# A three-layer relational graph convolution: dense ranges of targets per layer, rectifying apart from the products, and the places for count chunks

## The chip, the cores and the metric

The program runs on one NeuronCore of one Trainium2 chip. The metric is the device time of one launch in microseconds, as the median of several runs. Below, PE is TensorE (PEld its weight loads), DVE is VectorE, ACT is ScalarE, POOL is GpSimd and SP is SyncE, which here only issues DMAs. Times inside an execution are in microseconds from the start of the profiled span.

## The reference, cut to what matters

There are 6250 nodes of 128 features and 100,000 edges, sorted by target. Targets are drawn as `6250 * uniform ** 2`, so low nodes get many edges and high nodes few; sources and the four edge types are uniform.

```python
def _rgcn_conv(x, edge_index, edge_type, W, root, bias):
    src, dst = (edge_index[0], edge_index[1])
    x_src = x[src]
    out = x @ root + bias
    for r in range(N_REL):
        mask = (edge_type == r).astype(x.dtype)
        s = jax.ops.segment_sum(x_src * mask[:, None], dst, num_segments=N_NODES)
        c = jax.ops.segment_sum(mask, dst, num_segments=N_NODES)
        mean = s / jnp.maximum(c, 1.0)[:, None]
        out = out + mean @ W[r]
    return out
for l in range(N_LAYERS - 1):
    x = jax.nn.relu(_rgcn_conv(x, edge_index, edge_type, weights[l], roots[l], biases[l]))
x = _rgcn_conv(x, edge_index, edge_type, weights[-1], roots[-1], biases[-1])
# and outside: layernorm(x_in + x)
```

## The kernel before, in words

**Two ways to sum edges.** Edges are cut in groups of 512 (four tiles of 128). A *sparse* group is gathered: POOL issues one indirect DMA for each tile (`gather`, L771), which fetches the 128 rows `x @ W[r]` of the tile's edges from the table `ytab` into a ring with places for nine groups; DVE builds a weighted one-hot matrix `S` for each tile (`build`, L1412), and PE multiplies and adds up the four tiles (L934). A *dense* range covers at most 116 neighbouring targets with many edges. For it the kernel keeps a matrix of edge counts, all 6250 sources by 4 x 128 (type, target), cut in 49 blocks of 128 sources; PE multiplies each block with the node features, which are split in two float32r parts `xs` (L1017, two products a block, 25 pieces of two blocks a range). There are eleven ranges to be had, and `WINDOWS = (5, 11, 11)` says how many each of the three layers (0, 1 and 2) takes densely. The edges of the others are gathered.

**Built and loaded ranges.** The counts are the same in every layer. The layer that uses a range first *builds* them: bins (`P`, PE L986 and L988 out of DVE's L1443 to L1447), one-hot matrices on DVE (L1462, L1463), their product on PE (L1033), a copy out of PSUM by ACT to `afull` (L1145), a copy to float16 in `aring` (L1149), and a store to `a_dram`. A later layer *loads* them: SP brings chunks of four blocks (512 KB) from `a_dram` to `aring`, which has `AS = 2` places, and ACT widens each of a chunk's two pieces to `afull` (L1095), which has six places. A place of `aring` is free when both pieces of its chunk have been widened. Layer 0 builds five ranges, layer 1 loads these and builds six, layer 2 loads all eleven. A range's last product is followed by a multiplication with the mean's weights on DVE (`F`, L1565) and four small products (`G`, L960); a range in the same PSUM bank as the one ahead of it waits for that one's `F`.

**Between layers.** When all sums of a block of 128 nodes are added (`A`, DVE L1434), it is rectified on DVE (L1552) and multiplied by the next layer's weights on PE (L811, L816, L817), copied out by ACT (L1048 to L1053) and stored by SP to `ytab` and `hrows`. All of this is one item `E` of the plan: 49 for layer 0 and 49 for layer 1. Layer 2 has items `L` (last transposes, layer norm, output) in their place. A layer starts with its thirteen `X` items: SP loads four blocks of features to `xst`, which has `XS = 3` places, and ACT (L1125) and DVE (L1557) split them. POOL begins a layer's gathers when the last `ytab` rows are stored.

**What sets the order.** `schedule` writes one list of items for each layer by walking a small model of the engines: a sparse group `S` is placed when the model has gathered it, a dense item when it is due, with `pace` stretching the dense items over the time that the gathers take. Each engine then goes through this list in order and waits on semaphores. So PE, DVE, ACT and SP keep the plan's order, whatever the real times are; POOL issues all gathers in order and waits only for a free place in the ring (`s_pe`).

Of the kernel before, what the change touches and what calls it, by code (L numbers as in the profile page):

```python
# [108 lines left out]
def schedule(pl, R, first):  # L109
# [26 lines left out]
    for li in range(NL):  # L136
# [8 lines left out]
        dense = []  # L145
# [63 lines left out]
        while True:  # L209
# [13 lines left out]
            full = pl.NB if m == NS else min(pl.need[sparse[m - 1]], pl.NB) if m > 1 else 0  # L223
            nx = dense[0] if dense else None
            x_done = not any(it[0] == "X" for it in dense)
            if free and n < len(arrive) and arrive[n] <= pe:
                dve = max(dve, pe - 6) + 0.26 * ntile[n] + 0.35
                pe = max(pe, dve - 4) + 0.22 * ntile[n] + 0.1
                eaten.append(pe + 0.3)
                summed(("S", n))  # L230
            elif x_done and li < NL - 1 and done < full:
                items.append(("E", done))
                done += 1
                pe += 1.4
                act = max(act, pe) + 1.4
            elif li == NL - 1 and x_done and done < full and (full - done >= 4 or full == pl.NB):
                take = min(4, full - done)
                items.append(("L", tuple(range(done, done + take))))
                done += take
                pe += 0.9  # L240
            elif late and added[1] == W and full >= KH:
                if li < NL - 1:
                    items.append(("E", late.pop(0)))
                    pe += 1.4
                    act = max(act, pe) + 1.4
                else:
                    items += [("L", tuple(late[a:a + 4])) for a in range(0, len(late), 4)]
                    pe += 0.25 * len(late)
                    late = []
            elif nx and (free or nx[0] != "G") and (nx[0] != "C" or li or n >= min(first, NS)) and (n == NS or (nx[0] == "X" and not li) or due <= pe):  # L250
                dense.pop(0)
                if nx[0] == "G":
# [9 lines left out]
            elif n < NS or dense:  # L262
                if not free:
                    pe = batches[0][-1][1] + LAG + 0.1
                elif n < len(arrive) and arrive[n] > pe:
                    pe = min(arrive[n], max(due, pe + 0.1)) if nx else arrive[n]
                elif not step_pool():
                    assert nx
                    pe = due
            elif late or done < pl.NB:  # L270
                raise AssertionError
            else:
                break
# [5 lines left out]
def rgcn_kernel(nc, x, src, dst, typ, weights, roots, biases, c_ident, c_iota, c_tri, c_col, c_need,  # L279
# [110 lines left out]
    with ctx:  # L390
# [1008 lines left out]
        def dve_fast(e):  # L1399
# [128 lines left out]
            for li, items in enumerate(layers):  # L1528
                for pos, it in enumerate(items):
# [46 lines left out]
        def step(who, fn, dma=False):  # L1576
            steps.append((who, fn, dma))

        def loop(n, body):
            outer = list(steps)  # L1580
            steps.clear()
            body()
            inner = list(steps)
            steps[:] = outer
            steps.append(("loop", n, inner))
            assert inner[0][0] == "DVE"
            step("DVE", lambda e, i: e.memset(g_junk[:], 0.0))

        g_idx, g_sidx = sb("g_idx", [P, 1], I32), sb("g_sidx", [P, 1], I32)
        g_key, g_pri, g_mul = sb("g_key", [P, 1]), sb("g_pri", [P, 1]), sb("g_mul", [P, 1])  # L1590
        g_f, g_t, g_w = sb("g_f", [P, 1]), sb("g_t", [P, 1]), sb("g_w", [P, 1])
        g_junk = sb("g_junk", [1, 1])
# [4 lines left out]
        def dve(fn):  # L1597
            step("DVE", fn)

        def equal_keys(limit, dump):  # L1600


            dve(lambda e, i: e.tensor_scalar(g_kb, iota[:], 0.0, g_key[:, 0:1], ALU.mult, ALU.add))
            step("PE", lambda e, i: e.transpose(psT[1][:, 0:P], g_kb, ident[:]))
            dve(lambda e, i: e.tensor_scalar(g_m, psT[1][:, 0:P], g_key[:, 0:1], None, ALU.is_equal))
            dve(lambda e, i: e.tensor_tensor(g_ml, g_m, lower, ALU.mult))
            dve(lambda e, i: e.tensor_reduce(g_pri[:], g_ml, AX.X, ALU.add))
            dve(lambda e, i: e.tensor_scalar(g_f[:], g_pri[:], 0.0, None, ALU.is_equal))
            dve(lambda e, i: e.scalar_tensor_tensor(g_f[:], g_key[:], float(limit), g_f[:], ALU.is_lt, ALU.mult))
            dve(lambda e, i: e.scalar_tensor_tensor(g_t[:], g_key[:], dumpc[:, dump:dump + 1], g_f[:], ALU.subtract, ALU.mult))  # L1610
            dve(lambda e, i: e.tensor_tensor(g_sidx[:], g_t[:], dumpc[:, dump:dump + 1], ALU.add))

        def count_tile():
            dve(lambda e, i: e.tensor_copy(g_key[:], keyc[:, bass.ds(i, 1)]))
            equal_keys(NK, 1)
            dve(lambda e, i: e.tensor_reduce(g_mul[:], g_m, AX.X, ALU.add))
            step("POOL", lambda e, i: e.indirect_dma_start(
                cnt_dram, bass.IndirectOffsetOnAxis(ap=g_sidx[:, 0:1], axis=0), g_mul[:], None,
                compute_op=ALU.add), True)

        def weigh_tile():
            dve(lambda e, i: e.tensor_copy(g_key[:], keyc[:, bass.ds(i, 1)]))
            dve(lambda e, i: e.tensor_scalar(g_idx[:], g_key[:], float(NK - 1), None, ALU.min))
            step("POOL", lambda e, i: e.indirect_dma_start(
                g_mul[:], None, cnt_dram, bass.IndirectOffsetOnAxis(ap=g_idx[:, 0:1], axis=0)), True)
            dve(lambda e, i: e.tensor_scalar(g_mul[:], g_mul[:], 1.0, None, ALU.max))
            dve(lambda e, i: e.reciprocal(g_mul[:], g_mul[:]))
            dve(lambda e, i: e.scalar_tensor_tensor(g_mul[:], g_key[:], float(NK), g_mul[:], ALU.is_lt, ALU.mult))
            dve(lambda e, i: e.tensor_copy(wc[:, bass.ds(i, 1)], g_mul[:]))

        def sum_tile(li):
            dve(lambda e, i: e.tensor_copy(g_idx[:], idxc[:, bass.ds(i, 1)]))
            dve(lambda e, i: e.tensor_copy(g_key[:], dstc[:, bass.ds(i, 1)]))
            dve(lambda e, i: e.tensor_copy(g_w[:], wc[:, bass.ds(i, 1)]))
            step("POOL", lambda e, i: e.indirect_dma_start(
                g_x, None, Y[li % 2], bass.IndirectOffsetOnAxis(ap=g_idx[:, 0:1], axis=0)), True)
            dve(lambda e, i: e.tensor_scalar(g_x, g_x, g_w[:, 0:1], None, ALU.mult))
# [125 lines left out]
```

## Time and profile before

| | us |
|---|---|
| median of three runs | 2505.31 (2501.68 to 2508.5) |
| the profiled execution | 2505.75 |
| its span, first to last instruction | 2503.8 |
| PE busy | 1745.4 (70%) |
| POOL busy | 1502.5 (60%) |
| DVE busy | 1302.4 (52%) |
| ACT busy | 1157.1 (46%) |
| mean granted TensorE clock | 0.837 |

An engine's busy time counts the time in which it has an instruction in work. Matmuls overlap in the array, so a busy PE is not PE at its peak. No engine is busy all the time, so the shares alone do not say what bounds the kernel; the stages of each layer have to be looked at apart.

### The profile page before, as it was taken

How to read it: one execution, taken by the hardware profiler on the slowest of the kernel's cores; microseconds unless marked ns; L12 is line 12 of the kernel's file. 1: busy time of each engine (PE TensorE's matmuls, PEld its weight loads, DVE VectorE, ACT ScalarE, POOL GpSimd, SP SyncE). 2: the span in 40 equal slices, each digit the busy share in tenths (PEclk: the TensorE clock that was granted, in tenths of full speed). 3: DMA queues.
4: the chain of work that ended last, by engine and by line, in shares of the span. 5: the costliest groups of instructions: out<-in, count | busy, mean ns of one | idle time of the engine just before them, and what ended most of it. 6: DMA issues, size and time to landing. Idle time of an engine off the chain costs nothing.

```text
span 2503.8 us, 29330 instructions
## 1 busy us (share of the span) xinstructions
PE 1745.4 (70%) x8378; PEld 1220.1 (49%) x8378; DVE 1302.4 (52%) x4300; ACT 1157.1 (46%) x1701; POOL 1502.5 (60%) x1442
## 2 busy tenths in 40 slices
PE   7512267578788787728897787878845878788853
PEld 4202154245455455427675455555534666666642
DVE  4987179589787654302255666656502223223344
ACT  4300000134565566526656666757834555555510
POOL 0388638767666666265566666666046666666663
PEclk9755577789899888959998989989977999988966
DMA  6311112223333344447763444434365566666631
GB/s 199 113 28 49 45 36 63 72 91 101 114 129 128 125 143 136 149 128 213 215 180 121 139 142 139 140 127 144 137 201 144 180 182 202 191 191 191 197 95 47
DMA packets 170297, 335.90 MB, mean 134 GB/s; under 512 B 34624, under 2 KB 85440, under 8 KB 170132
## 3 DMA queue, kind: packets, MB, share of 16 engines
q1 hardware_dynamic: 120584, 236.44, 28.1%
q0 software_dynamic: 45888, 93.92, 14.4%
q10 hardware_dynamic: 3660, 3.60, 0.6%
q8 instruction: 72, 1.18, 0.2%
q14 instruction: 93, 0.76, 0.1%
HBM read 215.17 MB, written 118.65 MB: 133 GB/s over the span
## 4 chain that ended last, share of the span: by engine, by line
PE 36%; DVE 21%; issue 14%; another core or an unknown queue 11%; ACT 8%; DMA 6%; DVEq 2%; ACTq 1%; SPq 1%
PE psD L1017 12%; DMA aring<-a_dram 6%; DVE S L1412 4%; PE psRB L934 3%; PE psT L1033 3%; ACT afull L1095 3%; PE psGR L934 3%; PE psB L1017 3%; PE psY L811 3%; DVE V L1447 3%; ACT afull L1145 3%; DVE V L1463 2%; PE psT L811 2%; DVE V L1462 2%
## 5 line engine op out<-in xcount | busy, mean ns | idle before, releaser
L771 POOL DMA_INDIRECT ring<-ytab,idxc x1370 | 1418.5, 1035 | 954.0 <-issue 423.3
L1017 PE MATMUL psD<-afull,xs 128*128 128x512 f32 (+1 forms) x1960 | 695.3, 478 | 239.6 <-issue 90.7
L1017 PEld LDWEIGHTS psD<-afull,xs 128*128 128x128 f32 (+1 forms) x1960 | 389.0, 208 | 359.0 <-issue 145.6
L1095 ACT ACTIVATE afull<-aring 128x1024 fp32r<-128x1024 f16 (+1 forms) x400 | 396.3, 1033 | 347.8 <-DMA aring<-a_dram 154.8
L1412 DVE TENSOR_SCALAR S<-iota,relc,wc 128x128 f32<-128x128 f32 x1434 | 401.2, 361 | 117.6 <-remote 83.2
L1462 DVE TENSOR_SCALAR V<-iota,recs 128x128 f16<-128x128 f16 x686 | 182.6, 266 | 251.3 <-remote 94.1
L1149 ACT ACTIVATE aring<-afull 128x1024 f16<-128x1024 f32 x275 | 286.1, 1040 | 25.8 <-issue 0.7
L1145 ACT ACTIVATE afull<-psT 128x512 fp32r<-128x512 f32 x365 | 210.2, 592 | 160.5 <-PE psT L1033 79.2
L934 PE MATMUL psRB<-S,ring 128*128 128x128 f32 (+1 forms) x1336 | 212.2, 303 | 103.4 <-issue 85.3
L934 PEld LDWEIGHTS psRB<-S,ring 128*128 128x128 f32 (+1 forms) x1336 | 198.8, 216 | 121.0 <-issue 88.0
L1463 DVE TENSOR_SCALAR V<-iota,recs 128x512 f16<-128x512 f16 x686 | 244.3, 356 | 0.0
L934 PE MATMUL psGR<-S,ring 128*128 128x128 f32 x1404 | 216.9, 304 | 31.7 <-issue 27.6
L934 PEld LDWEIGHTS psGR<-S,ring 128*128 128x128 f32 x1404 | 207.0, 217 | 47.7 <-issue 31.5
L1017 PE MATMUL psB<-afull,xs 128*128 128x512 f32 x686 | 193.7, 426 | 23.0 <-issue 12.3
L1033 PE MATMUL psT<-V 128*128 128x512 f16 x464 | 176.1, 414 | 42.6 <-issue 24.4
L1125 ACT ACTIVATE xs<-xst 128x512 fp32r<-128x512 f32 (+1 forms) x39 | 23.2, 596 | 357.5 <-DMA xst<-in_x 190.9
L1017 PEld LDWEIGHTS psB<-afull,xs 128*128 128x128 f32 x686 | 131.7, 203 | 65.5 <-issue 26.6
L1145 ACT ACTIVATE afull<-psY 128x512 fp32r<-128x512 f32 x174 | 103.0, 592 | 93.4 <-PE psT L1033 36.8
L811 PE MATMUL psY<-wt,node 128*128 128x512 f32 (+1 forms) x174 | 100.2, 661 | 35.5 <-DVE node L1552 16.0
L1557 DVE TENSOR_TENSOR xs<-xst,xs 128x512 fp32r<-128x512 f32 (+1 forms) x39 | 25.9, 664 | 186.7 <-ACT xs L1125 161.2
L986 PE MATMUL psB<-V 128*128 128x98 f16 (+2 forms) x340 | 92.8, 273 | 33.4 <-DVE V L1447 27.5
L1434 DVE TENSOR_TENSOR node<-node,psGR 128x128 f32 x194 | 55.8, 287 | 115.2 <-issue 67.7
(207 smaller groups left out, 1667.2 us busy)
## 6 DMA issues: line engine op xcount, KB each, us to landing
aring<-a_dram SPq DMA_DIRECT2D x192, 512.0 KB
a_dram<-aring SPq DMA_DIRECT2D x132, 512.0 KB
ytab<-yst SPq DMA_DIRECT2D x144, 256.0 KB
ring<-ytab,idxc POOLq DMA_INDIRECT x1370
hrows<-yst SPq DMA_DIRECT2D x96, 64.0 KB
xst<-hrows SPq DMA_DIRECT2D x24, 256.0 KB
xst<-in_x SPq DMA_DIRECT2D x12, 256.0 KB
yst<-in_x SPq DMA_DIRECT2D x11, 256.0 KB
```

The costliest lines, as they stand in the source:

```text
L771: e.indirect_dma_start(rows_at(n, i, m), None, Y[li % 2], bass.IndirectOffsetOnAxis(ap=idxc[0:m, t:t + 1], axis=0)).then_inc(landed(n), 16)
L811: e.matmul(y_bank(li, k)[0:bw[k], :], h, wt[:, li].rearrange("i r o -> i (r o)"), start=True, stop=True).then_inc(q["s_ym"], 1)
L934: last = e.matmul(o, rows_at(n, i, m), S[0:m, n % NS, i, :], start=(i == 0), stop=(i == len(tiles[g]) - 1))
L986: e.matmul(psB[:, 0:2 * n], pbp[:, v, i, :], pbc(v, n)[:, i].rearrange("p a c -> p (a c)"), start=first, stop=end, skip_group_check=True)
L1017: last = e.matmul(bank[:], xs[0:m, s, i, :], a, start=(i == 0 and s == 0), stop=(i == NB - 1 and s == 1))
L1033: e.matmul(tbank(u)[:], ohs[:, v % NO, :], ohk[:, v % NO, :], start=(j == 0), stop=(j == c - 1)).then_inc(q["s_bd"], 1)
L1095: e.activation(afull[:, n % AF, 0:m, :], aring[:, cc % AS, o:o + m, :], ACT.Copy).then_inc(q["s_cv"], 1)
L1145: e.activation(afull[:, n % AF, j, :], tbank(u)[:], ACT.Copy).then_inc(q["s_tA"], 1)
L1149: e.activation(aring[:, cc % AS, half:half + m, :], afull[:, n % AF, 0:m, :], ACT.Copy).then_inc(q["s_cv"], 1)
L1412: last = e.tensor_scalar(S[:, n % NS, i, :], iota[:], relc[:, t:t + 1], wc[:, t:t + 1], ALU.is_equal, ALU.mult)
L1462: e.tensor_scalar(ohs[:, v % NO, :], iota16[:, 0:P], recs[:, 0, at:at + 1], None, ALU.is_equal)
L1463: e.tensor_scalar(ohk[:, v % NO, :], iota16[:], recs[:, 1, at:at + 1], None, ALU.is_equal).then_inc(q["s_oh"], 1)
```

## The change

`WINDOWS` becomes (5, 10, 11): layer 1 takes ten ranges densely, and gathers the four groups (sixteen tiles) of the eleventh; layer 2 still takes eleven, loads ten and builds the eleventh. Since layer 2 has a built range now, the PSUM banks of its loaded ranges swap: ranges 0, 2, 4, 6 and 8 use `psB` in place of `psD`, the others `psD`. The built counts of the eleventh range are still stored to `a_dram`, though nobody loads them.

The item `E` is parted: a new item `R` rectifies a block on DVE, and `E` holds the rest. Up to three blocks may wait between their `R` and their `E`; in the model a block waits 4 us after its `R` (`EASE`) and 1.5 us after the product before (`ROWS`).

`aring` gets a third place, `xst` loses one of its three. The small columns of a branch that the run does not take are put in one tile (`g_cols`), which frees a little memory and moves no work.

```diff
-WINDOWS = (5, 11, 11)
+WINDOWS = (5, 10, 11)
...
-LAG, ENDING, BEHIND, SPREAD, TURN = 12.0, 100.0, 20.0, 10.0, 6.0
+LAG, ENDING, BEHIND, SPREAD, TURN, EASE, ROWS = 12.0, 100.0, 20.0, 10.0, 6.0, 4.0, 1.5
...
+        ready, row_at = [], 0.0
...
+            over = n == NS and not dense
+            more = li < NL - 1 and x_done and (done < full or (late and added[1] == W and full >= KH))
...
-            elif x_done and li < NL - 1 and done < full:
-                items.append(("E", done))
-                done += 1
+            elif ready and (pe >= max(ready[0][1] + EASE, row_at + ROWS) or (over and (len(ready) > 2 or not more))):
+                items.append(("E", ready.pop(0)[0]))
                 pe += 1.4
                 act = max(act, pe) + 1.4
+                row_at = pe
+            elif more and len(ready) < 3:
+                k = done if done < full else late.pop(0)
+                done += done < full
+                items.append(("R", k))
+                ready.append((k, pe))
...
-    AS = 2
-    XS = 3
+    AS = 3
+    XS = 2
...
-                    elif it[0] == "E":
+                    elif it[0] == "R":
                         k = it[1]
                         e.wait_ge(q["s_acc"], added(li, pos))
```

The lines of the changed program stand five further down (L1022 for L1017, and so on). Three places show how the order moves.

SP's DMAs at the start of layer 1, from the last store of layer 0 on, before:

```order
L549 DMA hrows<-yst 106x128
L642 DMA aring<-a_dram 128x2048 x2
L654 DMA xst<-hrows 128x4x128 x4
L642 DMA aring<-a_dram 128x2048 x3
L654 DMA xst<-hrows 128x4x128
L642 DMA aring<-a_dram 128x2048
L654 DMA xst<-hrows 128x4x128
```

and now:

```order
L554 DMA hrows<-yst 128x128
L647 DMA aring<-a_dram 128x2048 x3
L659 DMA xst<-hrows 128x4x128 x3
L647 DMA aring<-a_dram 128x2048 x3
L659 DMA xst<-hrows 128x4x128
L647 DMA aring<-a_dram 128x2048
L659 DMA xst<-hrows 128x4x128
```

Three chunks of counts are asked for ahead of the features in place of two, and three feature tiles stand ahead of the next chunk in place of four.

PE at the end of layer 1, from the last products of its last built range on (L960, now L965, is `G`; L811 to L817, now L816 to L822, are a block's products for the next layer; L934, now L939, is a sparse group), before:

```order
L1017 MATMUL psD<-afull,xs 128x512 x6
L960 MATMUL psGR<-V,wt 128x128 x4
L811 MATMUL psT<-wt,node 128x512
L816 MATMUL psY<-ident,node 128x128
L817 MATMUL psY<-node,rt 128x128
```

and now:

```order
L1022 MATMUL psD<-afull,xs 128x512 x6
L965 MATMUL psGR<-V,wt 128x128 x4
L939 MATMUL psGR<-S,ring 128x128 x4
L939 MATMUL psRB<-S,ring 128x128 x12
L816 MATMUL psT<-wt,node 128x512
L821 MATMUL psY<-ident,node 128x128
L822 MATMUL psY<-node,rt 128x128
L939 MATMUL psRB<-S,ring 128x128 x4
```

Before, no sparse group is left behind the last range, and 14 blocks' products follow; now ten groups and 19 blocks follow.

PE in layer 2, at the end of its last range, before:

```order
L1017 MATMUL psD<-afull,xs 128x512 x12
L967 MATMUL psT<-ident,node 128x128 x4
L934 MATMUL psRB<-S,ring 128x128 x4
L1017 MATMUL psD<-afull,xs 128x512 x8
L952 MATMUL psT<-cinvr,ident 128x128 x4
L1017 MATMUL psD<-afull,xs 128x512 x4
L934 MATMUL psRB<-S,ring 128x128 x4
L1017 MATMUL psD<-afull,xs 128x512 x6
L960 MATMUL psRB<-V,wt 128x128 x4
L934 MATMUL psGR<-S,ring 128x128 x12
```

and now (L1038 is the product of one-hot matrices, L957 the broadcast of the mean's weights):

```order
L1038 MATMUL psT<-V 128x512
L1022 MATMUL psD<-afull,xs 128x512 x2
L939 MATMUL psGR<-S,ring 128x128 x4
L957 MATMUL psT<-cinvr,ident 128x128 x4
L1038 MATMUL psY<-V 128x512
L1022 MATMUL psD<-afull,xs 128x512 x2
L1038 MATMUL psT<-V 128x512
L1022 MATMUL psD<-afull,xs 128x512 x6
L965 MATMUL psRB<-V,wt 128x128 x4
L939 MATMUL psRB<-S,ring 128x128 x12
```

Between every two products with `xs` there stands a product of one-hot matrices now. The plan puts 8 sparse groups in each of ranges 1 to 10 of layer 2 and 22 behind them before; now it is 7 in each of ranges 1 to 8, 10 in range 9 (with the four bins of range 10), 16 in range 10 and 21 behind. In layer 1 it is 14 in ranges 5 to 8, 15 in range 9 and 10 in range 10 before; now 15 in ranges 5 to 8 and 14 in range 9.

## Rows read from the trace of the kernel before

**Rows 1.** Busy time by stage; columns: stretch, its length, busy and count by engine, clock, DMA share, GB/s.

```profile
310.00:1060.00 750.00, 564.91 (x2699) 361.55 (x2699) 527.67 (x1887) 324.15 (x532) 476.11 (x434) 0.85 0.33 106
1060.00:1155.00 95.00, 40.80 (x153) 31.59 (x154) 15.43 (x38) 37.13 (x45) 54.46 (x56) 0.66 0.54 163
1155.00:1310.00 155.00, 141.30 (x735) 111.41 (x734) 55.50 (x192) 99.00 (x113) 96.68 (x99) 0.98 0.68 204
1310.00:1745.00 435.00, 346.73 (x1673) 228.64 (x1672) 273.33 (x1022) 285.55 (x449) 278.56 (x281) 0.90 0.41 135
1745.00:1836.00 91.00, 77.31 (x337) 45.79 (x336) 38.36 (x161) 71.41 (x135) 6.07 (x6) 0.94 0.41 148
1836.00:1940.00 104.00, 47.59 (x197) 37.90 (x198) 21.61 (x61) 38.80 (x47) 69.86 (x72) 0.70 0.58 169
1940.00:2402.00 462.00, 376.30 (x1789) 295.08 (x1788) 134.49 (x503) 247.37 (x260) 301.21 (x318) 0.91 0.63 187
2402.00:2504.00 102.00, 39.27 (x205) 35.85 (x204) 47.09 (x188) 2.08 (x7) 49.37 (x53) 0.63 0.23 60
```

**Rows 2.** DVE in order of time at the close (F) of some ranges; start, length, instruction, idle before.

```profile
1307.51 0.69 DVE L1565 TENSOR_TENSOR V<-psD,V 128x512 f32<-128x512 f32 x1 [4.12 <-ACT V L1108]
...
1742.73 0.69 DVE L1565 TENSOR_TENSOR V<-psD,V 128x512 f32<-128x512 f32 x1 [1.60 <-PE psD L1017]
...
1805.98 0.69 DVE L1565 TENSOR_TENSOR V<-psD,V 128x512 f32<-128x512 f32 x1 [9.64 <-PE psD L1017]
...
1936.94 0.69 DVE L1565 TENSOR_TENSOR V<-psD,V 128x512 f32<-128x512 f32 x1 [4.26 <-PE psD L1017]
...
2400.77 0.69 DVE L1565 TENSOR_TENSOR V<-psD,V 128x512 f32<-128x512 f32 x1 [0.69 <-remote]
```

**Rows 3.** POOL's gathers in 1836:2404 as a group, then layer 2's first and last in time.

```profile
L771 POOL DMA_INDIRECT ring<-ytab,idxc x392 | 373.2, 952 | 278.2 <-issue 107.6 <-DMA hrows<-yst 84.7 <-remote 70.3
...
1837.96 0.95 POOL L771 DMA_INDIRECT ring<-ytab,idxc  x1 [84.67 <-DMA hrows<-yst]
...
2475.68 0.87 POOL L771 DMA_INDIRECT ring<-ytab,idxc  x1 [0.30 <-issue]
```

**Rows 4.** ACT's widening in 1155:1310, then in 1940:2402: count, busy, mean, idle before, releasers.

```profile
L1095 ACT ACTIVATE afull<-aring 128x1024 fp32r<-128x1024 f16 (+1 forms) x95 | 93.8, 1032 | 50.2 <-DMA aring<-a_dram 44.1 <-issue 4.5 <-PE psD L1017 1.6
...
L1095 ACT ACTIVATE afull<-aring 128x1024 fp32r<-128x1024 f16 (+1 forms) x243 | 240.5, 1033 | 190.6 <-DMA aring<-a_dram 91.1 <-remote 58.6 <-PE psB L1017 20.5
```

**Rows 5.** PE's products with xs in 1940:2402, same columns.

```profile
L1017 PE MATMUL psD<-afull,xs 128*128 128x512 f32 (+1 forms) x490 | 142.8, 429 | 29.5 <-issue 20.7 <-ACT afull L1095 8.3
L1017 PE MATMUL psB<-afull,xs 128*128 128x512 f32 (+1 forms) x481 | 139.4, 431 | 17.5 <-issue 12.1 <-ACT afull L1095 4.9
```

**Rows 6.** PE in order of time: a sparse group; two blocks' products at layer 0's end.

```profile
1170.20 1.05 PE L934 MATMUL psGR<-S,ring 128*128 128x128 f32 x8
...
1052.99 1.02 PE L811 MATMUL psT<-wt,node 128*128 128x512 f32 x2
...
1055.51 1.02 PE L811 MATMUL psY<-wt,node 128*106 128x512 f32 x2
```

**Rows 7.** Groups of the whole span: bins, and the blocks' products for the next layer.

```profile
L988 PE MATMUL psB<-V,tmask 128*4 128x128 f16 x340 | 77.7, 229 | 4.0 <-issue 4.0
...
L986 PE MATMUL psB<-V 128*128 128x98 f16 x192 | 42.6, 222 | 1.6 <-DVE V L1447 1.5
...
L811 PE MATMUL psY<-wt,node 128*128 128x512 f32 x170 | 98.2, 662 | 35.5 <-DVE node L1552 16.0 <-issue 11.0 <-ACT node L1070 8.5
...
L811 PE MATMUL psT<-wt,node 128*128 128x512 f32 x118 | 71.4, 691 | 26.6 <-DVE node L1552 18.6 <-issue 7.2 <-ACT afull L1145 0.6
```

**Rows 8.** ACT's last block of layer 1; DVE's splitting in the start of layer 1.

```profile
1834.95 0.37 ACT L1053 ACTIVATE node<-psY,bt 128x128 f32<-128x128 f32 x1
...
1125.81 0.69 DVE L1557 TENSOR_TENSOR xs<-xst,xs 128x512 fp32r<-128x512 f32 x1 [29.45 <-ACT xs L1125]
...
1142.37 0.69 DVE L1557 TENSOR_TENSOR xs<-xst,xs 128x512 fp32r<-128x512 f32 x1 [2.01 <-ACT xs L1125]
```

More of the change, by code:

```diff
@@ L240, in schedule @@
                 pe += 0.9
[L241 to L249, printed above, removed]
+            elif li == NL - 1 and late and added[1] == W and full >= KH:
+                items += [("L", tuple(late[a:a + 4])) for a in range(0, len(late), 4)]
+                pe += 0.25 * len(late)
+                late = []
             elif nx and (free or nx[0] != "G") and (nx[0] != "C" or li or n >= min(first, NS)) and (n == NS or (nx[0] == "X" and not li) or due <= pe):
@@ L269, in schedule @@
                     pe = due
+            elif ready:
+                pe = ready[0][1] + EASE
             elif late or done < pl.NB:
@@ L1586, in loop @@
             assert inner[0][0] == "DVE"
-            step("DVE", lambda e, i: e.memset(g_junk[:], 0.0))
+            step("DVE", lambda e, i: e.memset(g_junk, 0.0))
         g_idx, g_sidx = sb("g_idx", [P, 1], I32), sb("g_sidx", [P, 1], I32)
-        g_key, g_pri, g_mul = sb("g_key", [P, 1]), sb("g_pri", [P, 1]), sb("g_mul", [P, 1])
-        g_f, g_t, g_w = sb("g_f", [P, 1]), sb("g_t", [P, 1]), sb("g_w", [P, 1])
-        g_junk = sb("g_junk", [1, 1])
+        g_cols = sb("g_cols", [P, 7])
+        g_key, g_pri, g_mul, g_f, g_t, g_w, g_junk = (g_cols[0:1 if c == 6 else P, c:c + 1] for c in range(7))
         g_m, g_ml, g_kb = S[:, 0, 0, :], S[:, 0, 1, :], S[:, 0, 2, :]
@@ L1600, in equal_keys @@
         def equal_keys(limit, dump):
-            dve(lambda e, i: e.tensor_scalar(g_kb, iota[:], 0.0, g_key[:, 0:1], ALU.mult, ALU.add))
+            dve(lambda e, i: e.tensor_scalar(g_kb, iota[:], 0.0, g_key, ALU.mult, ALU.add))
             step("PE", lambda e, i: e.transpose(psT[1][:, 0:P], g_kb, ident[:]))
-            dve(lambda e, i: e.tensor_scalar(g_m, psT[1][:, 0:P], g_key[:, 0:1], None, ALU.is_equal))
+            dve(lambda e, i: e.tensor_scalar(g_m, psT[1][:, 0:P], g_key, None, ALU.is_equal))
@@ L1606, in equal_keys @@
             dve(lambda e, i: e.tensor_tensor(g_ml, g_m, lower, ALU.mult))
[L1607 to L1611, printed above, removed]
+            dve(lambda e, i: e.tensor_reduce(g_pri, g_ml, AX.X, ALU.add))
@@ L1613, in count_tile @@
+            dve(lambda e, i: e.tensor_scalar(g_f, g_pri, 0.0, None, ALU.is_equal))
+            dve(lambda e, i: e.scalar_tensor_tensor(g_f, g_key, float(limit), g_f, ALU.is_lt, ALU.mult))
+            dve(lambda e, i: e.scalar_tensor_tensor(g_t, g_key, dumpc[:, dump:dump + 1], g_f, ALU.subtract, ALU.mult))
+            dve(lambda e, i: e.tensor_tensor(g_sidx[:], g_t, dumpc[:, dump:dump + 1], ALU.add))
         def count_tile():
-            dve(lambda e, i: e.tensor_copy(g_key[:], keyc[:, bass.ds(i, 1)]))
+            dve(lambda e, i: e.tensor_copy(g_key, keyc[:, bass.ds(i, 1)]))
@@ L1623, in weigh_tile @@
[L1623 removed]
+            dve(lambda e, i: e.tensor_copy(g_key, keyc[:, bass.ds(i, 1)]))
+            dve(lambda e, i: e.tensor_scalar(g_idx[:], g_key, float(NK - 1), None, ALU.min))
             step("POOL", lambda e, i: e.indirect_dma_start(
[L1625 to L1626 removed]
@@ L1627, in weigh_tile @@
-            dve(lambda e, i: e.reciprocal(g_mul[:], g_mul[:]))
-            dve(lambda e, i: e.scalar_tensor_tensor(g_mul[:], g_key[:], float(NK), g_mul[:], ALU.is_lt, ALU.mult))
-            dve(lambda e, i: e.tensor_copy(wc[:, bass.ds(i, 1)], g_mul[:]))
+                g_mul, None, cnt_dram, bass.IndirectOffsetOnAxis(ap=g_idx[:, 0:1], axis=0)), True)
+            dve(lambda e, i: e.tensor_scalar(g_mul, g_mul, 1.0, None, ALU.max))
+            dve(lambda e, i: e.reciprocal(g_mul, g_mul))
+            dve(lambda e, i: e.scalar_tensor_tensor(g_mul, g_key, float(NK), g_mul, ALU.is_lt, ALU.mult))
@@ L1631, in sum_tile @@
+            dve(lambda e, i: e.tensor_copy(wc[:, bass.ds(i, 1)], g_mul))
         def sum_tile(li):
             dve(lambda e, i: e.tensor_copy(g_idx[:], idxc[:, bass.ds(i, 1)]))
-            dve(lambda e, i: e.tensor_copy(g_key[:], dstc[:, bass.ds(i, 1)]))
-            dve(lambda e, i: e.tensor_copy(g_w[:], wc[:, bass.ds(i, 1)]))
+            dve(lambda e, i: e.tensor_copy(g_key, dstc[:, bass.ds(i, 1)]))
+            dve(lambda e, i: e.tensor_copy(g_w, wc[:, bass.ds(i, 1)]))
             step("POOL", lambda e, i: e.indirect_dma_start(
```

7 lines of the change are left out of this document (3 added, 4 removed).

## The prediction

> **What bounds the kernel now.** I read the stages first, then the closings of the ranges, then who waits in each stage.
>
> The stages [rows 1] are layer 0 (310 to 1060), then for layer 1 its start, its loaded ranges, its built ranges and its end, then layer 2's start, loaded ranges and end. See in them that no engine is full everywhere: PE is busy 141.3 of 155 us in layer 1's loaded ranges, 346.7 of 435 in its built ranges, 376.3 of 462 in layer 2's ranges.
>
> The closings [rows 2] give the price of a range. Layer 1's ranges 5 to 9 close between 1307.5 and 1742.7: five built ranges in 435.2 us, 87.0 each, and all six take until 1806.0, 498.5. Layer 2's ranges 1 to 10 close between 1936.9 and 2400.8: 46.4 for a loaded one.
>
> POOL [rows 3] takes 0.95 us for a gather and 0.30 to the next, 1.25 in all, so layer 2's 442 gathers need 552 us. They take from 1838.0 to 2476.5, 638.5. POOL's idle time there beyond the 0.30 steps (107.6 in all) and the wait for the layer's start (84.7) is 86 us, in which it waits for a free ring place, that is for PE to come to a sparse group. So through the dense part of a layer PE's list sets the pace, and POOL follows; behind it POOL does.
>
> PE's own waits in layer 2 [rows 5] stand ahead of the products with `xs`: 29.5 and 17.5 us. ACT's widening [rows 4] is idle 190.6 us there, and 91.1 of it ends when a chunk of counts lands; in layer 1's loaded ranges it is 44.1 of 50.2. That is the wait which the third place goes at.
>
> **The change part by part.** The sum is made against the profiled execution's own 2505.75 us, 0.4 above the median of the runs shown.
>
> *Layer 1, one built range less.* Ranges 5 to 9 hold 71 sparse groups, 25 blocks and 22 bins before, and now 74, 26 and 18. A sparse group is 1.05 us on PE and a block 1.26 (two in 2.52) [rows 6]; a bin is four times 0.222 and 0.229 [rows 7], 1.8. Five ranges then take 435.2 + 3.2 + 1.3 - 7.2 = 432.5, against 498.5: 66.0 less. Behind the last closing, 14 blocks took 28.6 us, until ACT ended the last at 1835.3 [rows 2, 8]; now ten groups and five blocks more stand there, 10.5 + 6.3. The ten groups will have been gathered but for one or two, since POOL leads PE by the nine places of the ring. Net **-49.2**. The sixteen gathers more are 20 us of POOL, hidden as long as PE sets the pace: 458 of them need 573 us and the layer keeps over 680.
>
> *Layer 2, the eleventh range built.* Ranges 1 to 8 lose a sparse group each, -8.4. Range 9 gains two and four bins, 2.1 + 7.2. Range 10 becomes a built one: 87.0, with 16 groups for 14.2 (+1.9), no blocks (five, -6.3) and no bins (4.4, -7.9), so 74.7 for 46.4, +28.3. Behind it 21 groups are left for 22; that part goes at POOL's pace, four gathers of 1.25, -5.0. Together **+24.2**. If a built range's 87.0 is all needed, it is +36.5.
>
> *The third place, layer 2.* The trace shows no kernel with three places. Below, it gives PE what stands ahead of its products just behind a widening, 8.3 + 4.9 = 13.2 us [rows 5]; above, all of PE's idle time in the stage, 462 - 376.3 = 85.7 [rows 1]. I take PE's idle time by the share of ACT's that a landing ends (91.1 of 190.6, 48%), for ten ranges of eleven: **-37**. What is late next is PE itself, or POOL: layer 2 cannot save more than the 86 us that POOL waits.
>
> *The third place, layer 1.* Between 0 and PE's idle 13.7 us of 155; I take **-6**, as PE is nearly always busy there. The Trainium skill (Trainium Kernel Development and Optimization, Performance Expectations) speaks against reading it so: matmuls are pipelined, and their busy time is a bad measure of how near the engine is to its limit, the weight loads' is a good one. By that PE has room here, as the weight loads are busy 111.4 of the 155 us, and the term would be up to 43.6.
>
> *Rectifying ahead.* Over the whole span PE stands idle 16.0 + 18.6 us ahead of the blocks' products until DVE has rectified [rows 7]. The first product now comes two to ten items after its `R`, so that wait goes; above, 34.6 are won, below nothing, where PE then waits for something else. In layer 0 DVE is busy 527.7 of 750 and late for other items too. I take a third, **-12**. DVE's own cost stays: the same 98 instructions, for whose sums it has itself issued the additions just before.
>
> *Two places for features.* A tile's load is asked for when the tile two ahead, no longer three, has been split. At layer 1's start five tiles follow at 3.3 us each [rows 8], so a load has 6.6 us. Nothing is lost if it lands in that; if every one of the 26 tiles of layers 1 and 2 loses a tile's time, it is 86. SP asks in order, so these loads also stand behind chunk loads that wait for ACT. I take **+5**, near the lower end, as the chunks ahead of them come earlier now.
>
> *Nothing for the rest.* The thirteen stores of range 10's counts replace thirteen loads of the same size. The small tile `g_cols` is of a branch not taken. In both layers' starts the long wait (29.45 us on DVE in layer 1 [rows 8]) ends as POOL fills its ring; nothing of that changes.
>
> Sum: -49.2 + 24.2 - 37 - 6 - 12 + 5 = -75, so **2431 us**.
>
> **The rivals.**
>
> *The places set the pace of all loaded ranges.* PE's busy time hides gaps, and the waits for landing chunks are the path: 44 us in layer 1 and 83 in layer 2 (91.1 for ten ranges of eleven). For: in layer 1 ACT waits for hardly anything else. Against: PE's idle time is only 13.7 there, and in layer 2 half of ACT's idle time has other causes. Time: -49.2 + 24.2 - 83 - 44 - 12 + 5 = -159, 2347. The skill's sentence on busy time, above, would have it so. Everything under 2400 I count here.
>
> *Layer 2 gives it back.* The third place and the early rectifying bring nothing, as PE's idle time in layer 2 mostly ends with no release that the profile shows (20.7 of 29.5, 12.1 of 17.5), and the built range costs 36.5. Time: -49.2 + 36.5 + 5 = -8, 2498; with some of the gains 2475 to 2513.
>
> *Slower: the feature tiles.* With two places every tile of the starts of layers 1 and 2 waits for its load, asked for behind chunk loads in SP's one queue; PE's first range needs each tile. At 4 us a tile it is 104 us, 99 more than I took: 2530. It decides from 80 / 26, about 3.1 us a tile, on. Against: that is nearly the whole time of a tile now.
>
> **How the numbers follow.** My forecast, 2400 to 2475, has a chance of 0.58; the places as the whole path 0.17; layer 2 giving it back 0.15; the feature tiles 0.10. A measurement of this kernel can tell about 0.3% from no change, 7.5 us. Faster by more than that: 0.58 + 0.17 + 0.09 of the third case = 0.84; within it 0.05; slower 0.11. The range from 2368 to 2500 leaves out most of the feature tiles' case and the far half of the first rival's.
>
> **What would show it.** Right: layer 1's built ranges close five times at about 87 us, and layer 1 ends some 50 to 65 us earlier, measured from its start; layer 2's loaded ranges close some 5 us sooner each; ACT's idle time on landings in layer 2 falls well below 91.1; PE no longer waits for DVE's rectifying. Wrong: ranges of layer 2 that still take 46 us though no chunk is late; splits of features more than 4 us apart; a built range in layer 2 near 90 us; POOL idle in layer 1 for its own queue, not for PE.

## The result, and the profile after

The changed kernel takes **2446.36 us** in the median of nine runs (2440.74 to 2458.43), the kernel before 2503.75 on the same chip: a ratio of 0.9774, with an interval of 0.9751 to 0.9796. That is 57 us less, where 75 were forecast, and inside the range. The terms of the sum did much worse than the sum: the experiments below show that two of them, +24 and -37, are not there. That the sum came so near is in part luck, as terms that failed stood against each other. In the profiled executions layer 0 takes 21 us less than before, layer 1 takes 49 less, and layer 2 takes 6 more.

The stages of the profiled execution (span 2439.4), cut at the same events as in [rows 1]; columns as there, busy time and count of PE, its weight loads, DVE, ACT and POOL:

```profile
1132.00:1281.00 149.00, 141.41 (x731) 112.95 (x730) 54.37 (x190) 97.92 (x111) 96.71 (x101) 0.97 0.69 210
1281.00:1724.50 443.50, 345.09 (x1666) 228.49 (x1665) 265.80 (x1009) 286.39 (x453) 299.38 (x300) 0.90 0.42 137
1724.50:1767.50 43.00, 35.26 (x179) 22.68 (x179) 16.96 (x74) 19.44 (x57) 1.82 (x2) 0.94 0.49 157
1860.00:2343.50 483.50, 392.12 (x1897) 307.23 (x1896) 170.07 (x637) 274.41 (x311) 315.79 (x330) 0.91 0.58 179
2343.50:2439.00 95.50, 36.73 (x197) 33.49 (x197) 45.81 (x186) 2.08 (x7) 45.34 (x48) 0.65 0.24 64
```

The closings of ranges on DVE, in order of time (against [rows 2]): layer 1's last loaded and last range, then ranges 0, 8, 9 and 10 of layer 2:

```profile
1280.11 0.69 DVE L1570 TENSOR_TENSOR V<-psD,V 128x512 f32<-128x512 f32 x1 [7.09 <-remote]
1723.64 0.69 DVE L1570 TENSOR_TENSOR V<-psD,V 128x512 f32<-128x512 f32 x1 [10.08 <-PE psD L1022]
1859.13 0.69 DVE L1570 TENSOR_TENSOR V<-psB,V 128x512 f32<-128x512 f32 x1 [3.45 <-PE psB L1022]
2188.33 0.69 DVE L1570 TENSOR_TENSOR V<-psB,V 128x512 f32<-128x512 f32 x1 [16.27 <-remote]
2243.89 0.69 DVE L1570 TENSOR_TENSOR V<-psD,V 128x512 f32<-128x512 f32 x1 [4.46 <-PE psD L1022]
2342.64 0.69 DVE L1570 TENSOR_TENSOR V<-psD,V 128x512 f32<-128x512 f32 x1 [7.94 <-PE psD L1022]
```

Layer 1's loaded ranges take 149 us where it was 155, and 44.0 us stand between its last closing and layer 2's first gather, 12.0 more than before (forecast 16.8). Five built ranges of layer 1 take 443.5 (forecast 432.5). Eight loaded ranges of layer 2 take 329.2, 41.2 each, where it was 46.4. But the built range of layer 2 takes 98.8, not 74.7, and range 9 takes 55.6. Behind the last closing 97 us are left, where it was 103.

POOL's gathers around the end of layer 1 and the last one, in order of time (against [rows 3]):

```profile
1729.35 0.87 POOL L776 DMA_INDIRECT ring<-ytab,idxc  x1 [0.30 <-issue]
1767.59 0.96 POOL L776 DMA_INDIRECT ring<-ytab,idxc  x1 [37.37 <-DMA hrows<-yst]
...
2408.26 0.87 POOL L776 DMA_INDIRECT ring<-ytab,idxc  x1 [0.31 <-issue]
```

POOL waits 37.4 us for layer 2 to be allowed to start, where it was 84.7. Here is the gain of layer 1: its gathers themselves, from first to last, take 683.5 us, sixteen more of them than before; what came behind the last one is 47 us shorter. Layer 2's 442 gathers take 641.5 against 638.5: **nothing was won in layer 2**, though its places were to bring 37.

The groups that were to show it: ACT's widening in layer 2 (1860:2343.5), PE's products with `xs` there, and of the whole span PE's first products of a block (against [rows 4], [rows 5] and [rows 7]):

```profile
L1100 ACT ACTIVATE afull<-aring 128x1024 fp32r<-128x1024 f16 (+1 forms) x220 | 215.5, 1032 | 149.2 <-remote 56.8 <-PE psD L1022 46.0 <-PE psB L1022 19.9
```

```profile
L1022 PE MATMUL psD<-afull,xs 128*128 128x512 f32 (+1 forms) x584 | 181.3, 449 | 51.7 <-issue 21.4 <-ACT afull L1150 20.8 <-ACT afull L1100 9.4
L1022 PE MATMUL psB<-afull,xs 128*128 128x512 f32 x392 | 104.4, 413 | 9.2 <-issue 6.4 <-ACT afull L1100 2.6
```

```profile
L816 PE MATMUL psY<-wt,node 128*128 128x512 f32 x152 | 81.2, 617 | 9.8 <-ACT node L1075 8.3 <-ACT yst L1053 1.5
L816 PE MATMUL psT<-wt,node 128*128 128x512 f32 x136 | 73.0, 619 | 13.4 <-issue 11.7 <-ACT yst L1053 1.4 <-DVE node L1557 0.3
```

A landing chunk no longer stands among the first three reasons of ACT's idle time (91.1 us before), and PE waits 0.3 for rectifying where it was 16.0 + 18.6. With loaded ranges that close 5 us sooner, three signs came that I had named as showing the steps right. Two of the three I had misread: the runs show that the landings which ACT no longer waits for brought layer 2 nothing, and that the 5 us have another cause. A sign of being wrong came as well, a built range in layer 2 near 90 us.

### The profile page after: what moved, and what is told of

Same layout as the page of the kernel before. It is cut to its first block, busy times and chain, and to the rows that moved or that the text cites. A ratio compares the mean times of both kernels' runs of the same rounds, so it can differ in the third digit from the quotient of the medians.

```text
span 2439.4 us, 29132 instructions
## 1 busy us (share of the span) xinstructions
PE 1704.7 (70%) x8296; PEld 1202.4 (49%) x8296; DVE 1305.6 (54%) x4318; ACT 1128.2 (46%) x1675; POOL 1517.3 (62%) x1458
## 4 chain that ended last, share of the span: by engine, by line
PE 45%; DVE 18%; another core or an unknown queue 15%; issue 10%; ACT 9%; DVEq 1%; DMA 1%; ACTq 1%; SPq 0%
PE psD L1022 16%; PE psB L1022 6%; PE psGR L939 5%; PE psRB L939 4%; ACT afull L1150 4%; DVE S L1417 3%; PE psT L1038 3%; DVE V L1452 2%; PE psY L1038 2%; PE psY L816 2%; PE psT L816 2%; ACT afull L1100 2%; DVE rows L1267 1%; ACT aring L1154 1%
## 5 line engine op out<-in xcount | busy, mean ns | idle before, releaser
L776 POOL DMA_INDIRECT ring<-ytab,idxc x1386 | 1433.0, 1034 | 871.8 <-issue 421.1
L1022 PE MATMUL psD<-afull,xs 128*128 128x512 f32 (+1 forms) x1862 | 673.8, 485 | 223.0 <-ACT afull L1150 104.5
L1022 PEld LDWEIGHTS psD<-afull,xs 128*128 128x128 f32 (+1 forms) x1862 | 373.9, 211 | 335.3 <-ACT afull L1150 127.1
L1100 ACT ACTIVATE afull<-aring 128x1024 fp32r<-128x1024 f16 (+1 forms) x375 | 368.1, 1032 | 280.2 <-remote 129.7
L1417 DVE TENSOR_SCALAR S<-iota,relc,wc 128x128 f32<-128x128 f32 x1450 | 406.8, 362 | 116.7 <-remote 93.6
L939 PE MATMUL psRB<-S,ring 128*128 128x128 f32 (+1 forms) x1416 | 222.1, 301 | 72.8 <-issue 53.9
L939 PEld LDWEIGHTS psRB<-S,ring 128*128 128x128 f32 (+1 forms) x1416 | 207.1, 213 | 93.2 <-issue 56.9
L939 PE MATMUL psGR<-S,ring 128*128 128x128 f32 x1356 | 214.5, 309 | 41.0 <-issue 40.9
L1022 PE MATMUL psB<-afull,xs 128*128 128x512 f32 x686 | 190.3, 425 | 70.2 <-DVE xs L1562 51.2
L939 PEld LDWEIGHTS psGR<-S,ring 128*128 128x128 f32 x1356 | 205.5, 222 | 57.4 <-issue 44.0
L1038 PE MATMUL psT<-V 128*128 128x512 f16 x451 | 175.6, 418 | 53.1 <-issue 29.7
L1022 PEld LDWEIGHTS psB<-afull,xs 128*128 128x128 f32 x686 | 131.6, 202 | 105.3 <-DVE xs L1562 37.7
L1150 ACT ACTIVATE afull<-psY 128x512 fp32r<-128x512 f32 x184 | 109.3, 594 | 121.9 <-remote 66.8
L1038 PEld LDWEIGHTS psT<-V 128*128 128x128 f16 x451 | 43.7, 102 | 142.2 <-issue 103.1
L1452 DVE SCALAR_TENSOR_TENSOR V<-iota,colc,vals 128x98 f16<-128x98 f16 (+2 forms) x340 | 111.3, 389 | 0.0
```

The costliest lines, as they stand in the source:

```text
L776: e.indirect_dma_start(rows_at(n, i, m), None, Y[li % 2], bass.IndirectOffsetOnAxis(ap=idxc[0:m, t:t + 1], axis=0)).then_inc(landed(n), 16)
L939: last = e.matmul(o, rows_at(n, i, m), S[0:m, n % NS, i, :], start=(i == 0), stop=(i == len(tiles[g]) - 1))
L1022: last = e.matmul(bank[:], xs[0:m, s, i, :], a, start=(i == 0 and s == 0), stop=(i == NB - 1 and s == 1))
L1038: e.matmul(tbank(u)[:], ohs[:, v % NO, :], ohk[:, v % NO, :], start=(j == 0), stop=(j == c - 1)).then_inc(q["s_bd"], 1)
L1100: e.activation(afull[:, n % AF, 0:m, :], aring[:, cc % AS, o:o + m, :], ACT.Copy).then_inc(q["s_cv"], 1)
L1150: e.activation(afull[:, n % AF, j, :], tbank(u)[:], ACT.Copy).then_inc(q["s_tA"], 1)
```

## The experiments

Each run is given as a ratio to the kernel before in the same session, since sessions differ by 1.5% (2503.75 to 2540.9 for the kernel before). The ratio on record is not the quotient of the two medians shown; the two differ by up to 0.2%. Layer times are of the profiled executions, from a layer's first gather to the next layer's (or the end). Layer 0 is the time up to layer 1's first gather.

**The control.** The changed kernel without an edit, on another chip.

> The changed kernel itself once more, unedited, as the control for the other runs: a ratio to the kernel before of 0.977 again (0.975 to 0.980). Where another chip gives it another ratio, the single parts are compared with this run.

2454.78 us, ratio 0.9782 (0.9745 to 0.9819). Its layers take 1053, 734 and 672, the profiled one above 1047, 721 and 672.

**One part undone at a time.**

```diff
-WINDOWS = (5, 10, 11)
+WINDOWS = (5, 11, 11)
```

> The changed kernel with WINDOWS back at (5, 11, 11); three chunk places and the early rectifying stay. Theory of the prediction's sum (a range less in layer 1 is worth 49, the built range of layer 2 costs 24): 25 slower than the changed kernel's 2446, so 2471; layer 1's six built ranges close 88 apart and the layer takes 44 more, layer 2 takes 20 less. Rival (the built range of layer 2 cost 98 in the trace, so layer 2 gives back nearly all that layer 1 wins): within 8 of 2446.

2501.89 us, ratio 0.9879 (0.9848 to 0.9909): 1.0% above the control's ratio, some 25 us. The size is the sum's, the parts are not: layer 2 takes 677 with eleven loaded ranges at 46.5, so it did not get shorter; all of the difference is layer 1's, 771.

```diff
-    AS = 3
-    XS = 2
+    AS = 2
+    XS = 3
```

> The changed kernel with AS = 2 and XS = 3 again. Theory of the sum (37 in layer 2, 6 in layer 1, less 5 for the features): 38 slower, 2484; layer 2's loaded ranges take 46 again in place of 41, layer 1's change by about 1 each. Rival (POOL sets layer 2 and would take up what PE wins or loses): 2446 to 2456, the ranges longer but fewer gathers left behind them.

2485.43 us, ratio 0.9814 (0.9787 to 0.9842): 0.3 to 0.4% above the control, and the intervals overlap, so a loss of up to some 20 us is not excluded. The loaded ranges of layer 2 take 41.1 **with two places as with three** (41.4 in the control). So the places did not bring them from 46 to 41. What did is the sparse group less in each.

```diff
-                    elif it[0] == "R":
+                    elif it[0] == "E":
```

(and the plan's old item `E` in place of `R` and `E`)

> The changed kernel with rectifying and products of a block in one item E again. Theory of the sum: 12 slower, 2458. By the trace of the changed kernel, in which layer 0 took 21 less up to the first gather of layer 1: 2467, all of it ahead of that gather. Rival (layer 0's gain came from elsewhere): within 5 of 2446.

2508.69 us, ratio 0.9921 (0.9893 to 0.995): 1.4% above the control, some 35 us, about three times the sum's term. Layer 0 takes 1084 against the control's 1053, layer 1 756 against 734, in a profiled execution that took 17 us more than the median.

These three ran on another chip than the control. In their own session stands the run without the built range's copies (below), whose layers take 1048, 736 and 679. Against it, undoing the windows costs layer 1 35 us and layer 2 nothing (677), and undoing the rectifying costs layer 0 36, layer 1 20 and layer 2 5. With two places the layers take 1059, 757 and 679: layer 1 is 21 longer, in a profiled execution 12 us above its median. How much of that the places cost is open.

**One part alone, on the kernel before.** (WINDOWS alone was not run.)

```diff
-    AS = 2
-    XS = 3
+    AS = 3
+    XS = 2
```

> The kernel before with AS = 3 and XS = 2 alone. The prediction's sum: 38 faster (37 in layer 2, 6 in layer 1, less 5). Theory after the runs so far (POOL's gathers set layer 2 and hide the third place there): 8 to 20 faster, all of it in layers 0 and 1; the loaded ranges of layer 2 still 46 to 47 apart, although PE hardly waits for ACT's widening any more.

2498.11 us, ratio 0.9979 (0.9956 to 1.0003). Layer 2 takes 666, to the microsecond what it took before. Its widening and PE's products, in 1923:2385:

```profile
L1095 ACT ACTIVATE afull<-aring 128x1024 fp32r<-128x1024 f16 (+1 forms) x246 | 240.7, 1031 | 195.6 <-remote 100.5 <-PE psD L1017 38.4 <-PE psB L1017 34.4
```

```profile
L1017 PE MATMUL psD<-afull,xs 128*128 128x512 f32 (+1 forms) x490 | 145.5, 439 | 17.1 <-issue 15.1 <-ACT afull L1095 1.3
L1017 PE MATMUL psB<-afull,xs 128*128 128x512 f32 (+1 forms) x490 | 144.8, 436 | 17.9 <-issue 15.6 <-ACT afull L1095 1.7
```

ACT's wait for landings is gone from the row, PE's wait for ACT has fallen from 13.2 to 3.0, ACT is idle as long as before (195.6 against 190.6), and eight ranges still take 46.3 each. This is a wait that was removed and whose time went to another.

> The kernel before with rectifying and products parted (R and E) alone. The prediction's sum: 12 faster. Theory after the runs so far (undoing it cost 36 in the medians, 25 to 36 of it in layer 0): 20 to 36 faster, most of it ahead of layer 1's first gather.

2485.51 us, ratio 0.9924 (0.9894 to 0.9954), 19 us: layer 0 takes 1041 against 1068, layers 1 and 2 770 and 666, as before. In layer 0 PE's idle time ahead of the blocks' products and of their transposes falls from 57.5 to 17.0 us, and its idle time ahead of the products with `xs` rises from 34.0 to 59.0: part of what was won went to another wait.

**What sets layer 2: most of its gathers left out.**

```diff
-            for i, t in enumerate(tiles[g]):
+            for i, t in enumerate(tiles[g][0:1] if li == NL - 1 else tiles[g]):
                 m = rows_of[t]
                 e.indirect_dma_start(rows_at(n, i, m), None, Y[li % 2],
```

(and the ring's count of landings to match)

> The changed kernel, but in layer 2 POOL gathers only the first of each group's four tiles; PE still multiplies four, three of them with rows that an earlier layer left, so layer 2's sums leave three quarters of the sparse edges out. The list of PE is the same, so is all else. Theory (in layer 2 POOL's gathers set the pace, 11.7 for two groups, and with it hide what the third place and the built range do): loaded ranges fall from 41 to about 35 to 37 (PE is busy 281 of 329 in eight of them, 35.2 each), the built range from 98 to 70 to 80, layer 2 by 110 to 160 in all. Rival (PE's own list, with its waits, sets it): ranges stay at 40 to 41 and the built one above 90; only what stands behind the last closing gets shorter, some 45.

> As the run with the gathers of layer 2 cut to one tile in four (the sums leave three quarters of the sparse edges out there too), but with AS = 2 and XS = 3. Theory (the third place's 37 of the prediction is real for PE and was only hidden behind POOL): layer 2 takes 20 to 45 longer than with three places and cut gathers, with PE waiting for ACT's widening. Rival (PE did not wait for the place): layer 2 within 8 of the run with three places.

2258.01 us (ratio 0.8874) and 2319.97 (0.9136), on one chip. The answers stand in the stages: ranges 1 to 8 of layer 2 in the control, with cut gathers, and with cut gathers and two places; for the first two the built range under it:

```profile
1880.00:2211.00 331.00, 285.45 (x1381) 231.21 (x1380) 93.49 (x339) 199.22 (x212) 213.56 (x226) 0.93 0.65 204
2263.00:2362.00 99.00, 68.55 (x291) 46.62 (x291) 48.84 (x196) 53.53 (x77) 65.25 (x69) 0.79 0.35 116
```

```profile
1851.00:2100.00 249.00, 249.00 (x1373) 212.53 (x1372) 90.98 (x338) 198.86 (x213) 53.23 (x56) 1.00 0.74 227
2140.00:2199.00 59.00, 54.29 (x295) 39.13 (x293) 46.28 (x196) 51.74 (x77) 16.66 (x16) 0.97 0.40 138
```

```profile
1845.00:2145.00 300.00, 267.81 (x1379) 214.45 (x1378) 91.47 (x338) 199.55 (x211) 53.20 (x56) 0.98 0.63 187
```

PE does the same work in all three, some 1375 matmuls. With gathers it takes 331 us, without three quarters of them 249, and then it is busy in every one of them, at a granted clock of 1.00 (2.4 GHz throughout). That is 31.1 a range where it was 41.4. The built range falls from 99 to 59, the layer's start up to range 0 from 93 to 54, the layer from 672 to 466: more than I had expected. So PE's list does not set layer 2; the gathers do, and PE is slower for them: 46 of the control's 331 us it stands idle, and for the same matmuls it is busy 36 us more (the last section says what is in these).

And the third place is real: with cut gathers, two places (and three for the features again) take 300 us in place of 249, 6.4 a range, and the layer 519 in place of 466, 53 us. The reason is the one forecast, PE's products with two places and cut gathers:

```profile
L1022 PE MATMUL psD<-afull,xs 128*128 128x512 f32 x395 | 105.3, 410 | 14.4 <-ACT afull L1100 14.2
L1022 PE MATMUL psB<-afull,xs 128*128 128x512 f32 x392 | 105.0, 411 | 17.8 <-ACT afull L1100 17.6
```

32 us of waiting for ACT in eight ranges, and none with three places. In the kernel as it stands that gain is hidden behind the gathers.

**The built range's copies.**

```diff
+                        if li == NL - 1:
+                            continue
                         if cc >= AS:
                             e.wait_ge(s_as[cc % AS], 16 * (cc // AS))
```

(and no store of them)

> The changed kernel, but ACT makes no float16 copy of the built range of layer 2 and SP does not store it (25 copies of 1.04 on ACT, 13 stores; nobody reads them). If ACT sets the pace of that built range (its 98 in place of 74.7 forecast; PE stood idle 20.8 there until ACT had copied a product): the range takes 75 to 85, and as POOL's gathers behind it then start earlier or not, 2426 to 2440. If the gathers (68 in the range, 85 at 1.25) or the pauses that hit all engines set it: the range stays at 90 to 98 and the time within 5 of 2446.

2467.73 us, ratio 0.9773 (0.9737 to 0.9809), the control's. ACT loses 25 copies, and the range takes 100. The copies were free.

**The number of ring places.**

```diff
-    R = 9
+    R = 8
```

(and, in another kernel, `R = 10` with `NS = 5`)

> The changed kernel with eight ring places, R = 8, in place of nine. If the number of places bounds the rate (nine groups go round in 9 x 5.85 = 52 us, and a group's way round stays 52 us): 6.5 a group, 72 more in layer 2 and some 70 in layer 1. If PE's or POOL's own rate sets it: both layers within 10.

> The changed kernel with ten ring places, R = 10, and five places for S in place of six (for the memory). If the number of places bounds the rate: 5.2 a group, near the 5.0 that four gathers take, 60 to 70 less in layers 1 and 2 each. If not: layers 1 and 2 within 10; the fifth place of S less may cost DVE a few us.

2455.52 (ratio 0.966, 0.9636 to 0.9685) and 2471.99 (0.9729, 0.9702 to 0.9756). Layer 2 takes 676 and 684, layer 1 741 and 748; the ranges of layer 2 41.2 and 41.1. The places don't bound the rate. Eight places have the best ratio of all runs, but the control was in another session, where the kernel before took 2503.78 in place of 2540.9, and in absolute time the two are equal (2455.5 and 2454.8). That eight are faster is not shown.

**If a built range is free in layer 2, build two there.**

```diff
-WINDOWS = (5, 10, 11)
+WINDOWS = (5, 9, 11)
```

> The changed kernel with WINDOWS = (5, 9, 11): layer 1 builds four ranges, layer 2 builds two. Theory (gathers set layer 2, a built range there is hidden behind them): layer 2 stays within 10 of the control, although a second range takes some 100; layer 1 loses a range of 92, gains sixteen gathers and more behind the last closing, 20 to 50 less: 20 to 45 faster than the control. Rival (a built range costs layer 2 what it took longer, 99 less 41): layer 2 40 to 60 longer, layer 1 40 to 60 less, no change within 10 or slower.

2461.72 us, ratio 0.9805 (0.9765 to 0.9845): no gain over the control, in the same session. Half of the expectation held: layer 2 with two built ranges takes 680 against 672. The other half fell: layer 1, with a range less, takes 731 against 734, and its four built ranges 100 each in place of 91. Layer 1 gave no more: its 474 gathers take 696 us, 458 took 695.

## Why the prediction came out, and where its steps failed

**The step that failed** is the one that "what bounds the kernel" ends with: "through the dense part of a layer PE's list sets the pace, and POOL follows". I read POOL's idle time, 86 us in layer 2, as waiting for PE to come to a sparse group. It was not, and the trace of the kernel before shows it. The first of these gathers is the 49th group's and needs the ring place of the 40th; PE's row is that 40th group:

```profile
2111.94 0.94 POOL L771 DMA_INDIRECT ring<-ytab,idxc  x1 [0.30 <-issue]
2115.50 0.94 POOL L771 DMA_INDIRECT ring<-ytab,idxc  x1 [2.62 <-remote]
```

```profile
2104.28 1.05 PE L934 MATMUL psRB<-S,ring 128*128 128x128 f32 x8
```

POOL began to wait at 2112.88, and PE had ended the group at 2105.33. In layer 2 POOL pauses 40 times for more than 1 us, 95 us in all with the 0.30 of a step, and in 39 of them, 93 us, PE had ended the group in question before the pause began, by 5.7 us in the median. In layer 1 that holds of 23 pauses of 60 only, 45 us of 131: there POOL did wait for PE.

In place of PE's list, the gathers set the pace of layer 2: with three quarters of them left out, ranges 1 to 8 took 249 us and not 331. While they set it, a sparse group costs about 6 us of the layer:

| stretch | sparse groups | us | a group |
|---|---|---|---|
| layer 2, a loaded range, before | 8 | 46.3 | 5.8 |
| layer 2, ranges 1 to 8, two or three places | 56 | 329 to 331 | 5.9 |
| layer 2, the built range | 16 | 98.8 | 6.2 |
| layer 2, ranges 1 to 8 with (5, 9, 11) | 53 | 306 | 5.8 |
| layer 1, four built ranges with (5, 9, 11) | 68 | 401 | 5.9 |
| layer 1, all gathers, before | 111 | 685 | 6.2 |
| layer 1, all gathers, changed | 115 | 684 | 5.9 |

The groups are counted by the plan; in the traces one or two of them fall on the other side of an edge. The price holds for stretches and not for each range: range 9 of layer 2 takes 55.6 us for ten groups. By itself it proves little, since the plan spreads dense work by the gathers. The cut gathers prove it for layer 2, where the same list takes 4.4 us a group in ranges 1 to 8 and 3.7 in the built range. In layer 1 no gathers were cut; that they set its pace too is not shown.

So taking one group out of a loaded range of layer 2 brought 5.2 us, not the 1.05 that I took from its products on PE. By the same price range 10, with eight groups more, had to get some 47 longer, and did (52).

Point by point:

- *One built range less in layer 1*, -49.2: too large. Layer 1 took 49.0 less in the profiled execution and 36 less in the control's, some of it by the two other parts; with the windows undone it took 35 more, and the whole kernel some 25. The reason was half right. Layer 1's gathers from first to last took as long as before, 683.5 us; the range was worth something because before the change POOL had finished 85 us ahead of the layer, and now 37. A second range less brought nothing.
- *The eleventh range built in layer 2*, +24.2: not there. With the windows undone layer 2 took as long as with them. My difference between a built and a loaded range, 28.3, comes out near what PE's list shows once the gathers are cut (59.0 less 31.1), but the layer never felt it.
- *The third place in layer 2*, -37: not there either; 0 alone, 53 with cut gathers. PE does wait for a widening, as I had said, but the gathers hide it. I had written that layer 2 "cannot save more than the 86 us that POOL waits". It could save none of them.
- *The third place in layer 1*, -6: the place alone gave 5 us in all (by its interval from 1 lost to 11 won), 4 of them in layer 1. Undone, layer 1 took 21 more in one profiled execution; the size stays open.
- *Rectifying ahead*, -12: too small. Alone it is 19 us, and 35 when undone. I bounded it by the 34.6 us that PE waited for DVE. Left out was what PE stands idle ahead of the transpose that follows a block's product (L816 before, L821 now), 29.9 us, of which 16.2 for ACT to be done with the block ahead. It is 1.0 now, and 33.3 with the rectifying undone. The plan's `ROWS`, which parts one block's products from the next, is what in the change bears on it; it was not tried alone. The two rows, of the kernel before and of the changed one:

```profile
L816 PE MATMUL psY<-ident,node 128*128 128x128 f32 x96 | 30.2, 315 | 29.9 <-ACT node L1053 16.2 <-issue 13.7
```

```profile
L821 PE MATMUL psY<-ident,node 128*128 128x128 f32 x96 | 27.2, 283 | 1.0 <-DVE V L1468 0.9 <-issue 0.2
```

- *Two places for features*, +5: no loss is seen, though it was not tried alone. Layer 1's start takes 84.8 to its first closing (85.3 before), layer 2's 91.5 (99.0).

Of the rivals, "layer 2 gives it back" was right that the third place brings layer 2 nothing; the 36.5 that it gave the built range did not come, and rectifying ahead, which it put at nothing, brought layer 0 27 us when it was tried alone. The feature tiles did not come. "The places set the pace" gave the third place 83 us in layer 2; with cut gathers it is worth 53.

The Trainium skill's sentence that matmul busy time is a bad measure of the limit (Trainium Kernel Development and Optimization, Performance Expectations) holds here: in ranges 1 to 8 PE is busy 86% in the control and 100% with cut gathers, but for the same matmuls 285 and 249 us; the weight loads are busy 70% and 85%. The room on PE was there; it was the gathers that held it, not the third place.

What stays open is how the gathers hold up POOL and the others. In layer 2 POOL's gathers mostly come in eights, and then POOL waits; the profiled execution of the changed kernel, POOL, then PE, ACT and DVE, in order of time:

```profile
2004.34 0.94 POOL L776 DMA_INDIRECT ring<-ytab,idxc  x1 [0.30 <-issue]
2007.32 0.94 POOL L776 DMA_INDIRECT ring<-ytab,idxc  x1 [2.04 <-remote]
...
2021.25 0.94 POOL L776 DMA_INDIRECT ring<-ytab,idxc  x1 [0.30 <-issue]
2024.80 0.94 POOL L776 DMA_INDIRECT ring<-ytab,idxc  x1 [2.61 <-remote]
```

```profile
1998.79 1.05 PE L939 MATMUL psRB<-S,ring 128*128 128x128 f32 x8
...
2005.48 0.39 PE L939 MATMUL psRB<-S,ring 128*128 128x128 f32 x2 [0.41 <-issue]
2006.91 0.84 PE L939 MATMUL psRB<-S,ring 128*128 128x128 f32 x6 [1.03 <-issue]
```

```profile
2006.99 2.01 ACT L1100 ACTIVATE afull<-aring 128x1024 fp32r<-128x1024 f16 x2 [3.19 <-remote]
...
2007.09 1.23 DVE L1417 TENSOR_SCALAR S<-iota,relc,wc 128x128 f32<-128x128 f32 x4 [4.61 <-remote]
```

The gather at 2007.32 is the first of the layer's 42nd group and needs the ring place of the 33rd. PE has all 111 groups of the layer on record, and the 33rd is the one that ended at 1999.84. So POOL waited 2.04 us, from 2005.28 on, for a count that PE had given 5.4 us before it began to wait. POOL's wait looks like a count that arrives late while gathers are issued one behind the other; that is argued and not shown. It can't be all: PE itself stops for a microsecond amid a group's matmuls, where its program waits for no count, and PE, ACT, DVE and POOL begin again within half a microsecond of one another. Whether POOL's issuing or the rows' transfers lie behind this was not tried: the cut took both away.

## What to carry to other kernels

Before a wait is priced, find the resource whose removal would shorten the stage: a run with three quarters of the gathers left out told what no share of idle time had. Before an engine's idle time is read as waiting for another one, find when that one gave the release: here it had been given 5.7 us before POOL began to wait. A quantity that has about one price in every stretch, as a group has here, is a hint at what sets the pace, and leaving it out is the proof. And a part that brings nothing can be a good part behind another limit, to be kept for when that limit moves.

## What the hardware showed that I had not expected

Indirect gathers cost the other engines more than the wait for their rows. With 226 gathers in eight ranges the same matmuls kept PE busy 285 us in place of 249, the granted clock was 0.93 in place of 1.00, and PE stood idle 46 us; in the built range PE was granted 0.79 with 69 gathers and 0.97 with 16.

Where the 36 us come from shows in single rows, of the changed kernel and then with cut gathers. Beside gathers and without them twelve products with `xs` take the same, and a sparse group too (1.05 us; at 1998.79 above). The row at 2024.94 stands in a stretch that was granted 0.50, the lower level of 1.2 GHz, and there the group takes 1.91:

```profile
1999.60 3.01 PE L1022 MATMUL psB<-afull,xs 128*128 128x512 f32 x12
...
2024.94 1.91 PE L939 MATMUL psGR<-S,ring 128*128 128x128 f32 x8
```

```profile
1997.94 1.05 PE L939 MATMUL psRB<-S,ring 128*128 128x128 f32 x8
1998.74 3.01 PE L1022 MATMUL psD<-afull,xs 128*128 128x512 f32 x12
```

In the control 47 of the 331 us were granted the lower level, each time after PE had stood idle; with cut gathers PE was never idle, and none was. As an estimate from the clock (0.07 of 331), some 23 of the 36 us are the clock's; the rest stands in pauses between matmuls that count as busy. The Trainium skill (SBUF — State Buffer, Who interferes with whom) says that a DMA never contends with a compute engine. For PE these rows agree with it: a matmul beside gathers is no slower at the same clock.
